# First row worked anew, squares moved by one write and one read, and the gates of a unit's two experts spread by one transfer

## Chip, cores and metric

The kernel runs on one core of a Trainium2 chip. The metric is device time in microseconds (us) for the whole program.

## What is computed

Sixteen rows (batch entries) of 1024 tokens with 256 features go through a layer norm, and to the input are added one causal attention head and a mixture of 16 experts of which each token takes the 4 with the highest sigmoid gate. Everything is 32-bit.

```python
xn = _layernorm(x)                                   # x: (16, 1024, 256)
# attention
q, k, v = xn @ Wq, xn @ Wk, xn @ Wv                  # 256 -> 256
scores  = where(causal, q @ k.T / sqrt(256), -inf)
attn    = softmax(scores) @ v
# experts
probs   = sigmoid(xn @ expert_sel.T)                 # 16 experts
val, idx = top_k(probs, 4);  val = val / clip(val.sum(-1), 1e-9) * route_scale
hidden  = relu(xn @ keys[e])                         # 256 -> 64 for each expert
ffn     = sum over the chosen e of val[e] * (hidden @ values[e])
out     = x + attn + ffn
```

## The kernel before

Each 32-bit factor is split into a high part (float32r) and a low part, the rest; a product is then three matmuls (high by high, high by low, low by high). ScalarE rounds the high parts, VectorE and GpSimd make the low ones. The query and key weights are multiplied once, so that scores are `(xn A) xn^T`. The product of tokens and `keys` is done by a scheme of 7 block products for each of 4 groups (`P`, letters below), with sums of the token halves (`F`, `FH`, `FL`) and of the weight blocks (`up_sums`).

For each row there are 8 query tiles (0 to 7) and 16 units (0 to 15). A unit is one pair of experts (128 hidden features) for one half of the tokens (512). For it the gates of its two experts must lie in SBUF, spread over partitions: partitions 0 to 63 hold the gate of the first expert for the 512 tokens, 64 times the same line, and partitions 64 to 127 that of the second. The gates of a row come from a chain on VectorE (`choose`, parts C0 to C3), are turned by TensorE (`G`), and SyncE writes them to DRAM (`write_gates`, `GW`) and waits until they have landed. For each unit SyncE then spreads two lines of it (`spread_gates`, `GS`) into one of four buffers `gates[:, n]`. Unit u can be loaded once unit u-4 has been scaled by its gates (`h_ready`).

Transposes of normalised inputs and of probabilities are made in two steps. VectorE turns 32x32 squares in place (`turn_squares`, `turn_prob`), and DMAs by way of DRAM (`square_scratch`) move the squares to their places: `squares_out` writes, one transfer for each band of 32 partitions, `squares_back` reads. For the probabilities of tile i these are `PW` and `PR`, for half h of the next row's input `TW` and `TR`. A write must have landed before its read is issued. The exponential (`exponential`, L634) writes the probabilities in the order in which the squares are turned, and `round_prob` and `prob_low` make the high and low parts of the turned ones, for the attention product (`attend`, L1074 to L1076).

The order of all work is written out by hand as tokens: `FRONT` and `FIRST` for row 0, `ROW` for the others and `LAST` for row 15. Each engine walks the same list and does the kinds of work that are its own, in that order, so that its queue is strictly in order; a `+` marks work for the next row and a `-` for the row before. SyncE does `GW`, `GS`, `TW`, `TR`, `PW`, `PR`. ScalarE issues the loads of the input (`XL`), of the residual (`XR`) and the output stores (`RS`) on a queue of its own. In row 0 SyncE loads weights first, then the residual of row 0, writes row 0's gates and spreads the first four units before it walks the list.

Of the kernel before, what the change touches and what calls it, by code (L numbers as in the profile page):

```python
# [19 lines left out]
P = 128  # L20
F32 = mybir.dt.float32
F32R = mybir.dt.float32r
ALU = mybir.AluOpType
# [11 lines left out]
TOK = 512  # L35
# [8 lines left out]
FRONT = """  # L44
T0 T1 N3 N2 X0 X1 XS V1 V3 T3 T2 V2 V0 F B0 B1 V7 V6 B2 V5 V4 C0 C1 B3 C2 FH2 C3 B4 B5 Q3 B6 B7 Q1 Q0 G B8 FL2
"""
FIRST = """
Q2 FH1 FH3 FL1 FH4 FL3 FL4 S0 S1 XL+ E0 I0 P01 P02 Z0 P06 W0 TP0 E1 U0 S2 I1 P05 H0 O0 P07 L0 Y0 Z1 TP1 P03 PW0 U1
U2 H1 S3 PR0 P04 PW1 PH0 L1 J0 M+04 D0 P11 H2 U3 PL0 K1 GS4 PR1 L2 D1 P16 D2 E2 H3 N+1 I2 N+0 Z2 GS5 P12 L3 A0 TP2
W1 TV+0 U4 PH1 PL1 GS6 E3 P15 P17 D3 M+48 PW2 TW+0 H4 L4 A1 I3 O1 Z3 Y1 P13 U5 TP3 S4 U6 GS7 PR2 H5 PH2 PL2 L5 D4  # L50
GS8 PW3 GS9 H6 P14 D5 J1 L6 P21 K2 U7 GS10 D6 P26 E4 P22 H7 N+3 TR+0 N+2 W2 I4 Z4 TV+1 L7 U8 A2 PR3 P25 PH3 H8 TW+1
TP4 TH+0 PL3 O2 L8 S5 PW4 E5 TL+0 I5 D7 P27 TR+1 P23 U9 PR4 Z5 Y2 H9 TP5 U10 A3 PH4 TH+1 L9 S6 P24 D8 J2 GS11 PL4
U11 D9 P31 H10 H11 GS12 K3 L10 D10 PW5 L11 GS13 P36 E6 TL+1 I6 GS14 W3 F+ V+3 V+0 P32 P35 U12 FH+2 FL+2 Z6 V+2 TP6
V+1 D11 H12 O3 FH+1 L12 P37 FL+1 V+7 Y3 V+6 FH+3 P33 U13 FL+3 V+5 V+4 C+0 P34 A4 C+1 H13 U14 PR5 C+2 D12 L13 GS15
FH+4 PH5 PL5 FL+4 J3 XL++ H14 S7 L14 PW6 D13 C+3 A5 D14 E7 U15 PR6 G+ GW+ I7 PH6 H15 L15 PL6 R2 Z7 TP7 GS+0 Q+1 Q+0
RS2 D15 PW7 A6 R0 GS+1 GS+2 R1 RS0 GS+3 RS1
"""
# [23 lines left out]
def pieces(text, r):  # L81

    work = []
    for token in text.split():
        kind = token.rstrip("0123456789+-")
        rest = token[len(kind):]
        at = r + rest.count("+") - rest.count("-")
        number = rest.lstrip("+-")
        if kind in ("X", "B"):
# [128 lines left out]
def build(nc, x, xs, wqt, wkt, wvs, keys, values, route, ident_dram, mask_dram, out):  # L218
    ctx = ExitStack()
    with ctx:  # L220
# [160 lines left out]
        experts_hi = sem("experts_hi")  # L381
        experts_lo = sem("experts_lo")
        stats_done = sem("stats_done")
        aggr_done = sem("aggr_done")
# [63 lines left out]
        def _(sp):  # L448
            def load_ahead(n, tiles, into):
                sp.dma_start(xp[:, tiles], one_row(rows, n)[:, tiles]).then_inc(into, 16)  # L450

            def load_residual(n, k):
                pair = slice(2 * k, 2 * k + 2)
                sp.dma_start(xres[:, pair], one_row(rows, n)[:, pair]).then_inc(xres_in[k], 16)

            def spread_gates(r, u):

                g, n = u // 4, u % 4
                tok = slice(HALF_OF[n] * TOK, (HALF_OF[n] + 1) * TOK)
                for half in range(2):  # L460
                    e = 2 * (g + (4 * (n // 2))) + half
                    src = gate_dram[r % 2][e:e + 1, tok]
                    sp.dma_start(gates[half * ES:(half + 1) * ES, n],  # L463
                                 src.to_broadcast([ES, TOK])).then_inc(gates_in[n], 16)

            def next_gates(r, u):

                sp.wait_ge(h_ready, NU * r + u - 3)
                spread_gates(r, u)
# [37 lines left out]
            def input_back(r, h):  # L507
                sp.wait_ge(x_left[h], 16 * BANDS * r)
                squares_back(xp_half(h), NT, 2 + h, x_back[h])
# [5 lines left out]
            def prob_back(r, i):  # L515
                sp.wait_ge(p_left[i % 2], 16 * BANDS * (HALF * r + i // 2 + 1))
                squares_back(prob[:, i % 2, 0:(i + 1) * P], i + 1, i % 2, p_back[i % 2])

            sp.wait_ge(experts_lo, 5)
            for k in range(NBLK):  # L520
                load_residual(0, k)
            write_gates(0)
            sp.wait_ge(w_lo, 2)
            sp.wait_ge(experts_lo, FACTORS)
            for u in range(4):
                spread_gates(0, u)
            for step in WORK:
# [18 lines left out]
        def _(pool):  # L546
# [18 lines left out]
            inverse_deviation(0, 1)  # L565
            weight_low(2, flat(a_lo), a_raw, flat(a_hi))
            pool.wait_ge(up_in, 16)
            pool.wait_ge(a_full, DC)
            for n, (to, a, b, op) in enumerate(up_sums):
                if n > 1:  # L570
                    pool.wait_ge(weight_sums, n)
                nc.gpsimd.tensor_tensor(to, a, b, op).then_inc(weight_sums, 1)
            for n in range(PIECES):
                experts_low(n)
# [16 lines left out]
        def _(act):  # L591
# [34 lines left out]
            def exponential(r, i):  # L626
                n, banks = key_split(i)
                act.wait_ge(max_ready, NT * r + i + 1)
                if r == 0 and i == 0:
                    act.wait_ge(experts_lo, 2)  # L630
                if r or i > 1:
                    act.wait_ge(p_low, NT * r + i - 1)
                squares = lambda a, order: a.rearrange(f"p ({order} k) -> p g b k", b=BANDS, k=SQUARE)
                nc.scalar.activation(squares(prob[:, i % 2, 0:n * banks], "b g"), squares(scores_of(r, i), "g b"), ACT.Exp,  # L634
                                     bias=neg_max[:, i:i + 1],
                                     accum_out=row_sum[:, i:i + 1]).then_inc(exp_done, 1)
# [12 lines left out]
            def round_experts(n):  # L649
                _, hi, src = piece(n)  # L650
                if n >= FACTORS:
                    act.wait_ge(dn_in[n - FACTORS], 16)
                elif n in (2, 3, 4):
# [18 lines left out]
            def keep_sum(r, g):  # L672

                act.wait_ge(products, product_done(r, g, 6))
                if r or g:
                    act.wait_ge(sum21, GROUPS * r + g)
                copy(kept[:, 0], sums).then_inc(sum_kept, 1)
# [19 lines left out]
            def next_residual(r, k):  # L697

                wait_apart(act, stored[k], 16 * r, passed)
                pair = slice(2 * k, 2 * k + 2)  # L700
                act.dma_start(xres[:, pair], one_row(rows, r)[:, pair]).then_inc(xres_in[k], 16)
# [44 lines left out]
        def _(dve):  # L746
# [105 lines left out]
            def take_gates(job):  # L852
                r = job[1]
                dve.wait_ge(ring_full, job_done(*job))
                nc.vector.tensor_copy(gate_t[:], bank_of(job)[:, 0:P]).then_inc(ring_free, 1)

            def gated(r, u):

# [7 lines left out]
                else:  # L866
                    dve.wait_ge(sum21, GROUPS * r + g + 1)
                dve.wait_ge(gates_in[n], 32 * (GROUPS * r + g + 1))
                nc.vector.scalar_tensor_tensor(  # L869
# [77 lines left out]
            for step in WORK:  # L947
# [27 lines left out]
                elif kind == "G":  # L975
                    take_gates(step)
                elif kind == "F":
                    form_sums(step[1])
# [9 lines left out]
        def _(pe):  # L988
# [91 lines left out]
            def product(r, g, n):  # L1080
# [12 lines left out]
                to, opens = (chain if n in (1, 2, 4, 7) else sums), n in (1, 7)  # L1093
                if n == 1:
# [3 lines left out]
                    if r == 0 and g == 0:  # L1098
                        pe.wait_ge(experts_lo, PIECES)
                elif n == 2:  # L1100
# [24 lines left out]
            def down(r, u):  # L1125

                g, n = u // 4, u % 4
                hc, half, piece = g + (4 * (n // 2)), HALF_OF[n], ("D", r, u)
                pe.wait_ge(h_low_odd if u % 2 else h_low, (NU * r + u) // 2 + 1)
                for b in range(2):  # L1130
# [71 lines left out]
```

## Time and profile before

| | us |
|---|---|
| median of 3 runs | 1346.44 (1344.71 to 1348.46) |
| profiled execution | 1339.3 |
| its span, first to last instruction | 1337.3 |
| TensorE busy | 1300.1 (97%) |
| VectorE busy | 1162.6 (87%) |
| ScalarE busy | 701.5 (52%) |
| GpSimd busy | 237.3 (18%) |

The profile is one execution. Busy time of TensorE is the union of matmuls whose ends are modelled, so that a high share doesn't mean full rate. Waits are inferred from semaphores. Lines are those of the kernel before.

### The profile page before, as it was taken

Reading aid. Unit: us, or ns where it says so; the run is one execution under the profiler, and the core shown is the slowest. Engines: PE = TensorE matmul, PEld = TensorE weight load, DVE = VectorE, ACT = ScalarE, POOL = GpSimd, SP = SyncE. Lnnn points to the kernel's source line nnn. Section 1 sums busy time; section 2 is a strip of 40 time slices with the busy share of each in tenths; the row PEclk is TensorE's granted clock in tenths of the full one; section 3 lists DMA queues with packets and bytes.
Section 4 is the critical chain, followed back from the end, with each engine's and each line's share of the span. In section 5 each row is a group of like instructions: output and inputs, shape, how many; then the busy total and the mean of one; then the engine's idle time right before and its main releaser. Section 6 shows DMA issues by size and latency. Waiting matters only on the chain.

```text
span 1337.3 us, 24636 instructions
## 1 busy us (share of the span) xinstructions
PE 1300.1 (97%) x8491; PEld 1196.1 (89%) x8491; DVE 1162.6 (87%) x2594; ACT 701.5 (52%) x1424; POOL 237.3 (18%) x179
## 2 busy tenths in 40 slices
PE   5799999999999999999999999999999999999998
PEld 4698998989989899998989989899898999989998
DVE  7898998989989898898989989899898988989765
ACT  4464554645546455554645645455464555546453
POOL 5311211111120121211112111111211211111011
PEclk8899999999999999999999999999999999999999
DMA  3465646556565666655566466664656666566545
GB/s 129 149 188 164 189 138 194 165 181 192 147 191 153 185 184 188 185 160 175 164 196 191 141 186 181 178 190 149 193 151 186 184 188 184 159 181 176 151 142 155
DMA packets 199676, 230.14 MB, mean 172 GB/s; under 512 B 48256, under 2 KB 148608, under 8 KB 199552
## 3 DMA queue, kind: packets, MB, share of 16 engines
q1 hardware_dynamic: 161744, 180.33, 46.7%
q10 hardware_dynamic: 37808, 48.24, 11.2%
q8 instruction: 68, 1.11, 0.4%
q14 instruction: 56, 0.46, 0.1%
HBM read 157.17 MB, written 71.30 MB: 171 GB/s over the span
## 4 chain that ended last, share of the span: by engine, by line
PE 77%; DMA 9%; SPq 6%; DVE 5%; ACT 1%; issue 1%; POOL 0%; ACTq 0%; DVEq 0%
PE ps_acc L1140 8%; PE ps_acc L1142 8%; PE ps_acc L1138 8%; PE ps L993 7%; PE ps L995 7%; PE ps L994 7%; PE ps L1117 7%; PE ps L1118 6%; PE ps L1119 6%; DMA prob<-square_scratch 5%; PE ps_acc L1074 4%; SPq L463 4%; PE ps_acc L1075 4%; PE ps_acc L1076 4%; SPq L497 2%; DMA gate_scratch<-plus_space 1%
## 5 line engine op out<-in xcount | busy, mean ns | idle before, releaser
L579 POOL TENSOR_TENSOR h_lo<-hid,h_hi 128x512 fp32r<-128x512 f32 x128 | 181.6, 1419 | 966.7 <-ACT h_hi L593 966.7
L1142 PE MATMUL ps_acc<-dn_hi,h_lo 128*128 128x256 f32 x1024 | 289.5, 283 | 0.0
L1140 PE MATMUL ps_acc<-dn_lo,h_hi 128*128 128x256 f32 x1024 | 289.4, 283 | 0.0
L1138 PE MATMUL ps_acc<-dn_hi,h_hi 128*128 128x256 f32 x1024 | 289.1, 282 | 0.2 <-DVE h_lo L875 0.2
L593 ACT ACTIVATE h_hi<-hid 128x512 fp32r<-128x512 f32 x256 | 160.6, 628 | 137.3 <-DVE hid L869 74.5
L1138 PEld LDWEIGHTS ps_acc<-dn_hi,h_hi 128*128 128x128 f32 x1024 | 195.2, 191 | 8.1 <-DVE h_lo L875 0.8
L1140 PEld LDWEIGHTS ps_acc<-dn_lo,h_hi 128*128 128x128 f32 x1024 | 195.5, 191 | 6.2
L1142 PEld LDWEIGHTS ps_acc<-dn_hi,h_lo 128*128 128x128 f32 x1024 | 195.5, 191 | 0.0
L1074 PE MATMUL ps_acc<-v_hi,pt_hi 128*128 128x256 f32 x576 | 163.8, 284 | 8.2 <-DVE pt_lo L849 8.2
L1076 PE MATMUL ps_acc<-v_hi,pt_lo 128*128 128x256 f32 x576 | 162.6, 282 | 0.0
L1075 PE MATMUL ps_acc<-v_lo,pt_hi 128*128 128x256 f32 x576 | 162.6, 282 | 0.0
L634 ACT ACTIVATE prob<-ps,neg_max 128x128 f32<-128x128 f32 (+7 forms) x128 | 94.6, 739 | 78.2 <-DVE neg_max L898 48.7
L993 PE MATMUL ps<-xt_hi,q_hi 128*128 128x512 f32 (+4 forms) x384 | 131.2, 342 | 0.0
L994 PE MATMUL ps<-xt_lo,q_hi 128*128 128x512 f32 (+4 forms) x384 | 131.1, 341 | 0.0
L995 PE MATMUL ps<-xt_hi,q_lo 128*128 128x512 f32 (+4 forms) x384 | 131.0, 341 | 0.0
L849 DVE TENSOR_TENSOR pt_lo<-prob,pt_hi 128x128 fp32r<-128x128 f32 (+7 forms) x128 | 99.1, 775 | 30.6 <-ACT pt_hi L593 28.4
L869 DVE SCALAR_TENSOR_TENSOR hid<-ps,gates 128x512 f32<-128x512 f32 x128 | 87.9, 686 | 42.5 <-PE ps L1119 41.9
L1074 PEld LDWEIGHTS ps_acc<-v_hi,pt_hi 128*128 128x128 f32 x576 | 109.7, 190 | 16.7 <-DVE pt_lo L849 13.6
L593 ACT ACTIVATE pt_hi<-prob 128x128 fp32r<-128x128 f32 (+7 forms) x128 | 87.1, 680 | 66.6 <-DMA prob<-square_scratch 44.9
L641 ACT ACTIVATE prob<-prob,row_inv 128x128 f32<-128x128 f32 (+7 forms) x128 | 99.0, 774 | 37.9 <-DVE row_inv L890 37.9
L845 DVE STREAM_TRANSPOSE prob<-prob 128x128 f32<-128x128 f32 (+7 forms) x128 | 99.0, 773 | 20.5 <-ACT prob L641 17.8
L869 DVE SCALAR_TENSOR_TENSOR hid<-hid,gates 128x512 f32<-128x512 f32 x128 | 115.6, 903 | 0.8 <-DMA gates<-gate_scratch 0.5
(125 smaller groups left out, 3101.9 us busy)
## 6 DMA issues: line engine op xcount, KB each, us to landing
gates<-gate_scratch SPq DMA_DIRECT2D x512, 128.0 KB, 3.4
out<-xres ACTq DMA_DIRECT2D x64, 256.0 KB, 4.2
xp<-in_xs ACTq DMA_DIRECT2D x15, 1024.0 KB, 4.8
square_scratch<-xp SPq DMA_DIRECT2D x120, 128.0 KB, 2.3
xp<-square_scratch SPq DMA_DIRECT2D x30, 512.0 KB, 5.3
xres<-in_x ACTq DMA_DIRECT2D x60, 256.0 KB, 3.2
square_scratch<-prob SPq DMA_DIRECT2D x64, 128.0 KB, 3.3
prob<-square_scratch SPq DMA_DIRECT2D x16, 512.0 KB, 5.5
```

The costliest lines, as they stand in the source:

```text
L579: nc.gpsimd.tensor_tensor(h_lo[:, 1], hid[:, 1], h_hi[:, 1].bitcast(F32), ALU.subtract).then_inc(h_low_odd, 1)
L593: return nc.scalar.activation(to, of, ACT.Copy)
L869: nc.vector.scalar_tensor_tensor(out=hid[:, u % 2], in0=(chain, sums, hid[:, 0], hid[:, 1])[n], scalar=0.0, in1=gates[:, n], op0=ALU.max, ...
L993: nc.tensor.matmul(out_ap, s_hi, m_hi, start=(m == 0), stop=False)
L994: nc.tensor.matmul(out_ap, s_hi, m_lo, start=False, stop=False)
L995: ins = nc.tensor.matmul(out_ap, s_lo, m_hi, start=False, stop=(m == n - 1))
L1074: nc.tensor.matmul(to, hi, v_h, start=opens and kt == 0, stop=False, skip_group_check=True)
L1075: nc.tensor.matmul(to, hi, v_l, start=False, stop=False, skip_group_check=True)
L1076: ins = nc.tensor.matmul(to, lo, v_h, start=False, stop=closes and kt == i, skip_group_check=True)
L1138: nc.tensor.matmul(to, hi, dn_hi[:, hc], start=opens and t == 0, stop=False, skip_group_check=True)
L1140: nc.tensor.matmul(to, hi, dn_lo[:, hc], start=False, stop=False, skip_group_check=True)
L1142: ins = nc.tensor.matmul(to, lo, dn_hi[:, hc], start=False, stop=closes, skip_group_check=True)
```

## The change

Three edits. In the first one, the order of row 0 (`FRONT`, `FIRST`) is new. The writing of row 0's gates and its first four spreads become tokens of that order (`GW`, `GS0` to `GS3`), the residual loads of row 0 too (`XR`, on ScalarE's queue). GpSimd makes the low parts of the experts' up weights alone; the low parts of the down weights (`values`) go to VectorE (`BL7`, `BL8`). A group's products wait for just those weight parts that they use, and the down products for `values_lo`.

In the second, `squares_out` is one transfer of whole partition rows, and `squares_back` reads four pieces for each partition. To make this give the same transposes, the key order within the squares changes: the exponential reads scores with a step of four elements, and the input `xs` is laid out accordingly on its way to the chip.

In the third, `spread_gates` issues one transfer for both experts of a unit.

```diff
 def spread_gates(r, u):
-    for half in range(2):
-        e = 2 * (g + (4 * (n // 2))) + half
-        src = gate_dram[r % 2][e:e + 1, tok]
-        sp.dma_start(gates[half * ES:(half + 1) * ES, n],
-                     src.to_broadcast([ES, TOK])).then_inc(gates_in[n], 16)
+    e = 2 * (g + (4 * (n // 2)))
+    src = gate_dram[r % 2][e:e + 2, tok].unsqueeze(1).to_broadcast([2, ES, TOK])
+    sp.dma_start(gates[:, n], src).then_inc(gates_in[n], 16)
 def squares_out(of, tiles, slot, into):
-    there = square_dram[slot, 0:P * P * tiles].rearrange("(b i a m) -> a i b m", b=BANDS, i=SQUARE, a=BANDS)
-    for a in range(BANDS):
-        band = slice(a * SQUARE, (a + 1) * SQUARE)
-        sp.dma_start(there[a], of[band].rearrange("i (b m) -> i b m", b=BANDS)).then_inc(into, 16)
+    there = square_dram[slot, 0:P * P * tiles].rearrange("(p m) -> p m", p=P)
+    sp.dma_start(there, of).then_inc(into, 16)
 def squares_back(to, tiles, slot, into):
-    sp.dma_start(to, square_dram[slot, 0:P * P * tiles].rearrange("(p m) -> p m", p=P)).then_inc(into, 16)
+    there = square_dram[slot, 0:P * P * tiles].rearrange("(a p m) -> p a m", a=BANDS, p=P)
+    sp.dma_start(to.rearrange("p (a m) -> p a m", a=BANDS), there).then_inc(into, 16)
 def exponential(r, i):
-    squares = lambda a, order: a.rearrange(f"p ({order} k) -> p g b k", b=BANDS, k=SQUARE)
-    nc.scalar.activation(squares(prob[:, i % 2, 0:n * banks], "b g"), squares(scores_of(r, i), "g b"), ACT.Exp, ...
+    squares = lambda a, order: a.rearrange(f"p ({order}) -> p g b k", b=BANDS, k=SQUARE)
+    nc.scalar.activation(squares(prob[:, i % 2, 0:n * banks], "b g k"), squares(scores_of(r, i), "g k b"), ACT.Exp, ...
 ...
-for n in range(PIECES):
+for n in range(FACTORS):
     experts_low(n)
 ...
+def values_low(n):
+    lo, hi, src = piece(n)
+    dve.wait_ge(values_hi, n - FACTORS + 1)
+    nc.vector.tensor_tensor(lo, src, hi.bitcast(F32), ALU.subtract).then_inc(values_lo, 1)
```

## Rows read from the trace of the kernel before

**Rows 1.** Busy time of the page: us (share of the span) xinstructions.
```profile
PE 1300.1 (97%) x8491; PEld 1196.1 (89%) x8491; DVE 1162.6 (87%) x2594; ACT 701.5 (52%) x1424; POOL 237.3 (18%) x179
```

**Rows 2.** Waits of TensorE, longest first: us in total, times, longest us.
```profile
PE ps L1018 <- DVE xp L773: 10.4, 2, 9.5
PE ps_acc L1074 <- DVE pt_lo L849: 8.2, 11, 1.4
PE ps_acc L1033 <- DVE logit_space L931: 4.8, 1, 4.8
PE ps L993 <- DVE v_lo L791: 3.4, 1, 3.4
PE ps L1117 <- ACT ps L593: 3.2, 5, 1.4
PE ps L1117 <- DVE hid L869: 1.3, 1, 1.3
```

**Rows 3.** Stretches: length, busy us of each engine, PEclk, DMA share, GB/s.
```profile
27.00:39.00 12.00, 7.20 (x20) 5.38 (x20) 10.36 (x36) 5.38 (x9) 11.49 (x8) 0.64 0.27 88
39.00:45.00 6.00, 6.00 (x25) 5.20 (x26) 4.69 (x10) 2.15 (x4) 0.00 (x0) 0.65 0.18 56
...
765.60:846.70 81.10, 80.51 (x531) 74.19 (x530) 72.39 (x163) 43.17 (x89) 13.44 (x10) 1.00 0.60 176
```

**Rows 4.** DMA of the whole span: packets and queues (share of 16 engines).
```profile
DMA packets 199676, 230.14 MB, mean 172 GB/s; under 512 B 48256, under 2 KB 148608, under 8 KB 199552
...
q1 hardware_dynamic: 161744, 180.33, 46.7%
q10 hardware_dynamic: 37808, 48.24, 11.2%
```

**Rows 5.** DMA issues: KB each, median us from issue to landing.
```profile
gates<-gate_scratch SPq DMA_DIRECT2D x512, 128.0 KB, 3.4
out<-xres ACTq DMA_DIRECT2D x64, 256.0 KB, 4.2
xp<-in_xs ACTq DMA_DIRECT2D x15, 1024.0 KB, 4.8
...
xres<-in_x ACTq DMA_DIRECT2D x60, 256.0 KB, 3.2
square_scratch<-prob SPq DMA_DIRECT2D x64, 128.0 KB, 3.3
prob<-square_scratch SPq DMA_DIRECT2D x16, 512.0 KB, 5.5
```

**Rows 6.** DMA from 749.5 to 755 us, 40 slices: busy tenths, GB/s.
```profile
DMA  9679999994245569987599999999985412210000
GB/s 209 127 216 276 343 380 440 380 380 179 89 134 164 119 186 209 224 224 149 223 365 365 469 395 402 350 372 350 291 224 134 89 30 75 75 60 0 0 0 0
```

**Rows 7.** Gate transfers (L463, min/median/max ns to issue) and waits before L869.
```profile
L463 SPq DMA_DIRECT2D gates<-gate_scratch x512: 444/596/1967, 42.4 to 1314.0; - x171
```
```profile
  DMA gates<-gate_scratch: 0.5, 1
```

**Rows 8.** SyncE's issues at a row's end: start us, us.
```profile
767.91 2.37 SPq L463 DMA_DIRECT2D gates<-gate_scratch  x4
770.32 2.07 SPq L497 DMA_DIRECT2D square_scratch<-prob  x4
772.43 4.08 SPq L463 DMA_DIRECT2D gates<-gate_scratch  x4
```

**Rows 9.** The chain that ended last, the same stretch: start us, us.
```profile
766.25 1.57 DMA gate_scratch<-plus_space
...
770.32 0.58 SPq L497
770.95 0.43 SPq L497
...
776.56 6.01 DMA prob<-square_scratch
782.59 1.07 ACT pt_hi L593
783.69 1.24 DVE pt_lo L849
784.97 0.39 PE ps_acc L1074
```

**Rows 10.** Groups: count, busy us, mean ns, idle before; exponential, and VectorE operations.
```profile
L634 ACT ACTIVATE prob<-ps,neg_max 128x1024 f32<-128x1024 f32 x16 | 17.9, 1117 | 16.2 <-DVE neg_max L898 16.2
```
```profile
L931 DVE SCALAR_TENSOR_TENSOR logit_space<-plus_space,route_sb,gate_inv 128x128 f32<-128x128 f32 x16 | 9.0, 564 | 2.7 <-DVE gate_inv L930 2.7
L926 DVE TENSOR_TENSOR plus_space<-sel_prob,logit_space 128x128 f32<-128x128 f32 x16 | 8.7, 547 | 0.1
```

**Rows 11.** The page's costliest groups: all exponentials.
```profile
L634 ACT ACTIVATE prob<-ps,neg_max 128x128 f32<-128x128 f32 (+7 forms) x128 | 94.6, 739 | 78.2 <-DVE neg_max L898 48.7
```

More of the change, by code:

```diff
@@ L44 @@
 FRONT = """
-T0 T1 N3 N2 X0 X1 XS V1 V3 T3 T2 V2 V0 F B0 B1 V7 V6 B2 V5 V4 C0 C1 B3 C2 FH2 C3 B4 B5 Q3 B6 B7 Q1 Q0 G B8 FL2
+N3 T0 N2 X0 T1 X1 T3 XS T2 V0 V1 V7 F V4 B7 V6 V5 FH2 FL2 V3 V2 C0 C1 B0 B1 Q0 B2 Q1 B3 Q3 C2
 """
 FIRST = """
[L48 to L56, printed above, removed]
+B4 P01 C3 B5 FH1 S0 FH3 G FL1 B6 FL3 GW GS0 FH4 E0 P06 FL4 B8 XL+ P02 I0 GS1 Z0 S1 GS2 TP0 E1 BL7 I1 Q2 Z1 BL8 W0 S2
+U0 S3 TP1 PW0 H0 P05 O0 P07 L0 PR0 P03 Y0 PH0 U1 H1 GS3 U2 PL0 E2 D0 PW1 XR3 L1 H2 A0 P04 M+04 PR1 J0 I2 L2 U3 Z2
+TP2 D1 N+0 GS4 PH1 H3 PL1 N+1 P11 D2 TV+0 K1 XR1 P12 P16 PW2 L3 U4 XR0 E3 D3 GS5 W1 P15 A1 O1 M+48 GS6 P13 U5 P17
+PR2 H4 L4 H5 Y1 PH2 I3 L5 U6 TW+0 PL2 S4 D4 D5 GS7 Z3 P14 A2 H6 TP3 J1 TR+0 L6 P21 E4 GS8 GS9 N+2 I4 U7 K2 D6 N+3 Z4
+TP4 TV+1 PW3 PR3 GS10 P26 P22 PW4 TW+1 H7 U8 W2 S5 P25 P27 H8 GS11 O2 PH3 L7 PR4 TR+1 L8 GS12 Y2 D7 TH+0 PL3 P23 E5
+P24 D8 U9 U10 H9 H10 TL+0 L9 A3 J2 I5 L10 U11 PH4 Z5 S6 D9 PL4 TH+1 P31 D10 XR2 K3 E6 H11 TL+1 L11 P32 P36 U12 W3 F+
+V+5 I6 V+2 TP5 FH+2 P35 V+6 V+1 PW5 FL+2 GS13 V+3 H12 FH+1 L12 V+7 FL+1 O3 V+0 V+4 C+0 P37 D11 Z6 TP6 Y3 C+1 A4 PR5
+FH+3 FL+3 P33 PH5 U13 C+2 PL5 P34 PW6 S7 FH+4 H13 GS14 D12 FL+4 XL++ E7 GS15 A5 C+3 U14 L13 D13 J3 I7 U15 PR6 G+ GW+
+PH6 H14 GS+0 L14 Z7 TP7 H15 PL6 Q+0 Q+1 L15 PW7 D14 D15 R2 R0 R1 GS+1 GS+2 RS0 RS1 A6 GS+3 RS2
 """
@@ L382, in build @@
         experts_lo = sem("experts_lo")
+        values_hi = sem("values_hi")
+        values_lo = sem("values_lo")
         stats_done = sem("stats_done")
@@ L459, in spread_gates @@
                 tok = slice(HALF_OF[n] * TOK, (HALF_OF[n] + 1) * TOK)
-                for half in range(2):
-                    e = 2 * (g + (4 * (n // 2))) + half
-                    src = gate_dram[r % 2][e:e + 1, tok]
-                    sp.dma_start(gates[half * ES:(half + 1) * ES, n],
-                                 src.to_broadcast([ES, TOK])).then_inc(gates_in[n], 16)
-            def next_gates(r, u):
-                sp.wait_ge(h_ready, NU * r + u - 3)
+                e = 2 * (g + (4 * (n // 2)))
+                src = gate_dram[r % 2][e:e + 2, tok].unsqueeze(1).to_broadcast([2, ES, TOK])
+                sp.dma_start(gates[:, n], src).then_inc(gates_in[n], 16)
+            def next_gates(r, u):
+                if r == 0 and u < 4:
+                    sp.wait_ge(w_lo, 2)
+                    sp.wait_ge(experts_lo, FACTORS)
+                else:
+                    sp.wait_ge(h_ready, NU * r + u - 3)
                 spread_gates(r, u)
@@ L515, in prob_back @@
             def prob_back(r, i):
-                sp.wait_ge(p_left[i % 2], 16 * BANDS * (HALF * r + i // 2 + 1))
+                sp.wait_ge(p_left[i % 2], 16 * (HALF * r + i // 2 + 1))
                 squares_back(prob[:, i % 2, 0:(i + 1) * P], i + 1, i % 2, p_back[i % 2])
[L519 to L526, printed above, removed]
             for step in WORK:
@@ L571, in _ @@
                     pool.wait_ge(weight_sums, n)
+                if n == 2:
+                    weight_low(2, flat(a_lo), a_raw, flat(a_hi))
+                    pool.wait_ge(a_full, DC)
                 nc.gpsimd.tensor_tensor(to, a, b, op).then_inc(weight_sums, 1)
-            for n in range(PIECES):
+            for n in range(FACTORS):
                 experts_low(n)
@@ L632, in exponential @@
                     act.wait_ge(p_low, NT * r + i - 1)
-                squares = lambda a, order: a.rearrange(f"p ({order} k) -> p g b k", b=BANDS, k=SQUARE)
-                nc.scalar.activation(squares(prob[:, i % 2, 0:n * banks], "b g"), squares(scores_of(r, i), "g b"), ACT.Exp,
+                squares = lambda a, order: a.rearrange(f"p ({order}) -> p g b k", b=BANDS, k=SQUARE)
+                nc.scalar.activation(squares(prob[:, i % 2, 0:n * banks], "b g k"), squares(scores_of(r, i), "g k b"), ACT.Exp,
                                      bias=neg_max[:, i:i + 1],
@@ L652, in round_experts @@
                     act.wait_ge(dn_in[n - FACTORS], 16)
-                elif n in (2, 3, 4):
+                    copy(hi, src).then_inc(values_hi, 1)
+                    return
+                if n in (2, 3, 4):
                     act.wait_ge(up_in, 16)
@@ L674, in keep_sum @@
                 act.wait_ge(products, product_done(r, g, 6))
+                if r == 0 and g == 0:
+                    act.wait_ge(values_lo, 2)
                 if r or g:
@@ L697, in next_residual @@
             def next_residual(r, k):
-                wait_apart(act, stored[k], 16 * r, passed)
+                if r:
+                    wait_apart(act, stored[k], 16 * r, passed)
+                else:
+                    act.wait_ge(experts_lo, 5)
                 pair = slice(2 * k, 2 * k + 2)
@@ L867, in gated @@
                     dve.wait_ge(sum21, GROUPS * r + g + 1)
-                dve.wait_ge(gates_in[n], 32 * (GROUPS * r + g + 1))
+                if r == 0 and u == 0:
+                    dve.wait_ge(values_lo, 1)
+                dve.wait_ge(gates_in[n], 16 * (GROUPS * r + g + 1))
                 nc.vector.scalar_tensor_tensor(
@@ L976, in _ @@
                     take_gates(step)
+                elif kind == "BL":
+                    values_low(step[1])
                 elif kind == "F":
@@ L1093, in product @@
                 to, opens = (chain if n in (1, 2, 4, 7) else sums), n in (1, 7)
+                if r == 0 and g == 0:
+                    pe.wait_ge(experts_lo, left + 1)
                 if n == 1:
@@ L1128, in down @@
                 hc, half, piece = g + (4 * (n // 2)), HALF_OF[n], ("D", r, u)
+                if r == 0 and u < 4:
+                    pe.wait_ge(values_lo, u // 2 + 1)
                 pe.wait_ge(h_low_odd if u % 2 else h_low, (NU * r + u) // 2 + 1)
@@ L1181 @@
         "x": laid("L0_attn_x"),
-        "xs": laid("L0_attn_x").reshape(NB, 2, HALF, P, DC, BANDS, SQUARE).transpose(0, 1, 3, 5, 2, 4, 6),
+        "xs": laid("L0_attn_x").reshape(NB, 2, HALF, P, DC, SQUARE, BANDS).transpose(0, 1, 3, 6, 2, 4, 5),
         "wqt": laid("L0_attn_Wq").T,
```

11 lines of the change are left out of this document (2 added, 9 removed).

## The prediction

> **What bounds the kernel now.** I read the busy table first. TensorE is busy 97% of the span, VectorE 87%, ScalarE 52% [rows 1]. Then the waits of TensorE [rows 2]: the six longest come to 31.3 us, of which 10.4 is the wait for the first data and cannot go. The stretches [rows 3] place the rest. In the first row there is 4.8 us for the gates of row 0, 3.4 us for the last attention values, and a granted clock of 0.64 and 0.65 between 27 and 45 us, where 13.2 us of busy TensorE ran largely at the lower of its two levels (1.2 against 2.4 GHz). In a row of the steady part TensorE is busy 80.51 of 81.10 us. What is left there is the wait of the attention product for the low part of the turned probabilities (L1074), 8.2 us in 11 rows. The chain around it [rows 9] ends with a read of squares that lands 6.01 us after its issue at 776.56, and SyncE's own issues [rows 8] say why that read starts late: between 767.91 and 776.56 it issued four gate transfers, four band writes and four more gate transfers, one after another.
>
> So TensorE sets the time, and the whole reserve of this kernel is about 20 us. The transfers are under it: the gates made VectorE wait 0.5 us in 256 units [rows 7]. The question for this change is whether they stay under it.
>
> **The change, part by part.** (a) First row worked anew. It can give back the 4.8 and 3.4 us [rows 2] and part of the lower clock: 13.2 busy us at 0.645 would be 8.5 at full rate [rows 3], 4.7 us. Upper bound 12.9 us; lower bound 0, as new orders may only move a wait. Where it is paid, what is late next is the weights' low parts on GpSimd and VectorE.
>
> (b) Squares: four band writes become one, with one read as before. 24 of 40 SyncE issues a row around the probabilities and 6 around the input go, at 0.43 to 0.58 us each [rows 9]; both transfers still begin with a dimension of 128. Writes now go in whole partition rows, and the read takes four pieces for each partition, so as many small packets move as before, on the other side. I put the transfer's own cost at nothing: it trades 512 packets out and 128 back for 128 out and 512 back. The bounds are the landings of the two, 3.3 us and 5.5 us [rows 5], each of which could take the other's time. The gain is at most the 8.2 us of L1074.
>
> (c) The exponential now reads PSUM with a step of four elements. No ScalarE row here has such a read. The nearest rows are two VectorE operations on 128x128, one with a stepped write (564 ns) and one without (547) [rows 10]: 3% more. If it doubled, the largest (1117 ns) would cost 1.1 us more in the chain of L1074 and 94.6 us in all on ScalarE [rows 11], which idles 48% of the span. I take nothing; end to end it is 0 to 16 us.
>
> (d) Gates: two transfers of 64 partitions become one of 128. SyncE saves 256 issues of 0.6 us [rows 7], off the path except in that stretch. But the source changes its shape. Before, each source is one gate row repeated 64 times: its first dimension counts 64. Now it counts 2 (experts), then 64 (copies), then 512. The trace tells how a transfer is shared out: queue 10 holds 37808 packets [rows 4], and its transfers [rows 5] are 64 outputs and 60 residual loads of 256 packets and 15 input loads of 256, that is 35584; the other 2224 are 16 for each of the 139 transfers. Each was split sixteen ways and closed by sixteen engines, and in each the first dimension is 128. If the split goes along the first dimension, which is the natural thing for a machine that walks a pattern, the new source can only be cut into two shares, 64 packets of 2 KB each, on two of the sixteen engines. No transfer of this trace has a first dimension under 16, so the rows bound the price and don't decide it.
>
> Lower end: sixteen shares, 16 KB each, as now (two of 8 KB): landing 3.4 us [rows 5], hidden. Upper end: two shares of 131072 bytes. The rate of one engine is read in two places. In the nine slices of 0.14 us from 752.25 us with 90% or more [rows 6] the sixteen moved 291 to 469 GB/s, mean 373, which is 23.3 GB/s for each, or 24.5 while busy at a share of 95%: 131072 B / 24.5 GB/s = 5.35 us. Over the whole run queue 1 moved 180.33 MB in 46.7% of 16 engines' 1337.3 us [rows 4]: 18.0 GB/s, 7.3 us. I take 5.5 us, near the fast end, as fourteen engines would be lightly loaded beside the two.
>
> I take the two shares, since the pattern in the diff decides it for me: nothing in it gives the splitter a first dimension that sixteen divides. Taken so, the gates alone ask more than the old kernel's whole span of those two engines: 256 units x 5.5 us = 1408 us.
>
> The Trainium skill's page "DMA: Bandwidth & Descriptors", section "Rules for kernel authors", speaks against this part of the change: an outermost dimension of fewer than 16, "e.g. a leading zero-stride broadcast of c copies", confines the whole transfer to as many engines. No run shown so far has such a transfer; by that rule (c = 2 here) the forecast is the narrow one, and without it the wide rival below.
>
> **The sum.** The two engines also carry a sixteenth of all else. Busy share is 46.7 + 11.2% of 1337.3 us = 774 us per engine [rows 4]; the gates are 512 x 128 KB = 67.1 of 180.33 MB, so about 232 us of it; 542 us remain, or 404 at the faster rate. I take 500.
> Gates 1408 + rest 500 = 1908. Before the first gate transfer, at 42.4 us [rows 7], about 15 us of the rest is done: + 27. After the last (1314.0 us) come the last units and the output: + 23. At each row's end the gate rows are written and awaited (1.57 us, [rows 9]) with the queue of gates empty, and later units wait for TensorE: some 4 to 5 us a row, + 70. A row then lasts some 124 us. In all 2028 us against the profiled execution's 1339.3. That execution lies 7 us (0.5%) under the median of 1346.44, so I predict **2030 us**, slower by 51%. The gains of (a) and (b) vanish in it, since TensorE would then wait for gates in each unit.
>
> The bounds of this case: all at the fast rate with no idle time, 1370 + 404 + 27 + 23 = 1824; all at 18.0 GB/s, 1861 + 542 + 27 + 23 + 70 = 2523. Two more costs pull upward. Squares and gates share SyncE's queue, so a write and a read of squares each stand behind a gate share of 5.5 us; and a TensorE that pauses may be granted the lower clock, as it was between 27 and 45 us.
>
> **The rivals.** *Wide gates, faster.* The merged transfer is split sixteen ways after all, by its destination's 128 partitions. Its place is the same transfer, its price a landing of 3.4 to about 4.2 us (the 256 KB rows of [rows 5]), and it decides wherever that stays under the lead of four units that SyncE has. For it: every transfer so far was split in sixteen. Against it: every one so far had a first dimension that sixteen divides. Then (a) brings 6 to 13 us, (b) and the shorter SyncE queue 4 to 8: 1346 - 14 = 1332 us (1325 to 1337). This is the other sign.
> *Two shares on changing engines.* If the two engines change from transfer to transfer, the load evens out and only the landing grows, to some 8 us. Units are spaced by 81.1 / 16 = 5.1 us with four ahead, so it would be hidden: about 1340 us. Nothing in the rows says which engines take a share.
> *Wide gates, and the exponential pays.* With (c) at twice the time, the chain into L1074 grows by 1.1 us in each of 15 rows and eats the gain of (b); with a first row that gives nothing, 1346 + 16 = 1362 us; with one that gives 13, 1349.
> *The change doesn't do what it says*: four pieces per partition could make the read of squares longer by the difference of its two landings, 2.2 us; that is in the 1362.
>
> **How the numbers follow.** Two shares on fixed engines 0.85; wide gates and faster 0.10; changing engines 0.02, of which half is within 0.3%; wide with a slow exponential or read 0.03, of which 0.02 slower and 0.01 within. A change of 0.3% (4 us) is about what a measurement of this kernel can tell. So faster 0.11, same 0.02, slower 0.87. The range must hold 0.8, so nearly all of the first case: 1830 to 2400 us leaves out about 0.05 of it, the part above 2400, besides the 0.15 of the others.
>
> **What would show it.** Two shares: the packet count falls from 199676 to 184412 (gates 512 x 80 to 256 x 130, squares out 632 x 144 to 158 x 144, squares back 158 x 144 to 158 x 528); with sixteen shares it would be 187996. A gate transfer lands 8 us or more after its issue, VectorE's scaling by gates (L869) waits for DMA in most units, TensorE's busy share falls to about two thirds, and GB/s falls with no slice near full DMA share. The steady row lasts 115 to 140 us. (a): the 4.8 us wait before the first gate transpose shortens. (c): the 128x1024 exponential still takes about 1.1 us. The prediction is wrong if gate transfers land in under 5 us.

## The result, and the profile of the changed kernel

| | before | changed |
|---|---|---|
| median of 4 runs, us | 1345.58 (1344.15 to 1348.46) | 1911.73 (1910.14 to 1914.45) |
| profiled execution and its span, us | 1339.30, 1337.3 | 1914.45, 1912.6 |

The changed kernel takes 1.421 times as long (95%: 1.4185 to 1.4234). The page of the changed kernel, against [rows 1, 4, 5]: busy time, granted clock in forty slices, packets and queues, the chain's shares by engine, and some DMA issues (KB each, median us from issue to landing).

```profile
PE 1437.7 (75%) x8491; PEld 1305.0 (68%) x8491; DVE 1174.3 (61%) x2596; ACT 696.6 (36%) x1424; POOL 227.5 (12%) x177
...
PEclk9788798888979889797988988889788897989888
...
DMA packets 184407, 230.04 MB, mean 120 GB/s; under 512 B 32992, under 2 KB 133344, under 8 KB 184288
...
q1 hardware_dynamic: 145392, 179.22, 27.6%
q10 hardware_dynamic: 38896, 49.29, 7.9%
...
DMA 69%; PE 11%; SPq 9%; DVE 6%; issue 2%; ACT 2%; ACTq 0%; DVEq 0%; POOL 0%
...
gates<-gate_scratch SPq DMA_DIRECT2D x256, 256.0 KB
...
square_scratch<-prob SPq DMA_DIRECT2D x16, 512.0 KB, 15.5
prob<-square_scratch SPq DMA_DIRECT2D x16, 512.0 KB, 12.0
```

By these averages nothing is full: TensorE fell from 97% to 75%, and the DMA queues from 58% of sixteen engines to 36%. Yet DMA makes up 69% of the chain. The rows of squares say which: a write that took 3.3 us (one band of four, 128 KB) and a read that took 5.5 [rows 5] now take 15.5 (all 512 KB) and 12.0. For the gates the page prints no landing at all. A mean over sixteen engines hides this fault; a stretch shows it. DMA between 48 and 56 us, forty slices of 0.2 us (busy tenths, GB/s), when little but gates is under way:

```profile
DMA  1111111111111111118411111111111111111111
GB/s 51 51 51 51 51 51 51 51 51 51 51 51 51 51 51 51 51 51 261 121 59 51 51 51 51 51 51 51 51 51 51 51 51 51 51 51 51 51 51 51
```

A constant 51 GB/s at one tenth of the engines fits two of sixteen, 25.5 GB/s each. One gate transfer of 262144 bytes, half on each engine, then takes 131072 / 25.5 GB/s = 5.14 us. The spike belongs to a 64 KB write of squares: above the 51 GB/s its three slices hold 57.6 KB, and 14 of 16 shares of that write are 57.3.

SyncE's issues of that time (start us, us), the operations that scale by these gates, with the wait before each, and the write in the chain (start us, us to landing):

```profile
40.87 5.22 SPq L460 DMA_DIRECT2D gates<-gate_scratch  x3
46.14 4.96 SPq L495 DMA_DIRECT2D square_scratch<-prob  x1
```
```profile
49.67 0.69 DVE L875 SCALAR_TENSOR_TENSOR hid<-ps,gates 128x512 f32<-128x512 f32 x1 [3.96 <-DMA gates<-gate_scratch]
...
54.76 0.69 DVE L875 SCALAR_TENSOR_TENSOR hid<-ps,gates 128x512 f32<-128x512 f32 x1 [1.71 <-DMA gates<-gate_scratch]
...
59.88 0.69 DVE L875 SCALAR_TENSOR_TENSOR hid<-hid,gates 128x512 f32<-128x512 f32 x1 [4.42 <-DMA gates<-gate_scratch]
```
```profile
46.14 13.84 DMA square_scratch<-prob
```

Three gate transfers are queued, and they land one after another, 5.09 and 5.12 us apart, while fourteen shares of the write that was issued behind them pass. So the queue does not hold later transfers back as such; the gate transfers follow each other because they use the same two engines. The write lands at 59.98 us, right after the last gate: its two other shares stood behind the gates.

TensorE's waits, against [rows 2]; then what the gate scaling waits for (us, times); then SyncE's issues from 1090 us (start, us), against [rows 8], and the chain of that stretch, against [rows 9]:

```profile
PE ps_acc L1082 <- DVE pt_lo L848: 250.0, 30, 16.3
PE ps L1125 <- ACT kept L585: 75.9, 16, 13.8
PE ps L1125 <- DVE v_lo L790: 37.1, 14, 4.5
...
PE ps L1041 <- DVE logit_space L937: 3.0, 1, 3.0
```
```profile
  DMA gates<-gate_scratch: 110.7, 47
```
```profile
1091.96 1.05 SPq L460 DMA_DIRECT2D gates<-gate_scratch  x2
1093.06 3.15 SPq L495 DMA_DIRECT2D square_scratch<-prob  x1
1096.25 9.02 SPq L460 DMA_DIRECT2D gates<-gate_scratch  x2
1108.65 1.78 SPq L500 DMA_DIRECT2D prob<-square_scratch  x1
```
```profile
1093.06 15.58 DMA square_scratch<-prob
...
1112.99 13.94 DMA square_scratch<-prob
```

The largest loss is not a wait for gates. It is the attention product waiting for turned probabilities (L1082, the L1074 of before): 8.2 us have become 250.0. Their squares are written right behind two gate transfers, and the write lands 15.58 us after its issue; the two gate shares ahead of it are 10.3 us. Two gate issues after it hold SyncE for 9.02 us instead of some 1.2.

How long a row lasts can be read from the write of the gate rows, once a row (first and last start, us). Before it runs from 40.7 to 1252.2, 80.8 us a row; in the changed kernel 116.4:

```profile
L473 SPq DMA_DIRECT2D gate_scratch<-plus_space x16: 332/332/343, 37.7 to 1783.4; - x16
```

### The profile page after: what moved, and what is told of

Read it like the earlier page. It is cut to its first block, busy times and chain, and to the rows that moved or that the text cites. A ratio compares the mean times of both kernels' runs of the same rounds, so it can differ in the third digit from the quotient of the medians.

```text
span 1912.6 us, 23915 instructions
## 1 busy us (share of the span) xinstructions
PE 1437.7 (75%) x8491; PEld 1305.0 (68%) x8491; DVE 1174.3 (61%) x2596; ACT 696.6 (36%) x1424; POOL 227.5 (12%) x177
## 2 busy tenths in 40 slices
DMA packets 184407, 230.04 MB, mean 120 GB/s; under 512 B 32992, under 2 KB 133344, under 8 KB 184288
## 4 chain that ended last, share of the span: by engine, by line
DMA 69%; PE 11%; SPq 9%; DVE 6%; issue 2%; ACT 2%; ACTq 0%; DVEq 0%; POOL 0%
DMA square_scratch<-prob 53%; DMA prob<-square_scratch 12%; SPq L460 6%; SPq L500 2%; DVE hid L875 2%; DMA gate_scratch<-plus_space 2%; PE ps L1125 1%; PE ps_acc L1148 1%; PE ps_acc L1150 1%; PE ps_acc L1152 1%; DMA gates<-gate_scratch 1%; PE ps L1126 1%; PE ps L1127 1%; PE ps_acc L1082 1%; ACT pt_hi L585 1%
## 5 line engine op out<-in xcount | busy, mean ns | idle before, releaser
L1082 PE MATMUL ps_acc<-v_hi,pt_hi 128*128 128x256 f32 x576 | 187.7, 326 | 250.1 <-DVE pt_lo L848 250.0
L1082 PEld LDWEIGHTS ps_acc<-v_hi,pt_hi 128*128 128x128 f32 x576 | 131.3, 228 | 265.7 <-DVE pt_lo L848 263.1
L1148 PEld LDWEIGHTS ps_acc<-dn_hi,h_hi 128*128 128x128 f32 x1024 | 215.5, 210 | 20.7 <-DVE h_lo L881 11.9
L1150 PEld LDWEIGHTS ps_acc<-dn_lo,h_hi 128*128 128x128 f32 x1024 | 215.0, 210 | 7.8
L1125 PE MATMUL ps<-ts_hi,up_hi 128*128 128x512 f32 x256 | 116.8, 456 | 126.3 <-ACT kept L585 62.0
L585 ACT ACTIVATE h_hi<-hid 128x512 fp32r<-128x512 f32 x256 | 160.1, 626 | 116.4 <-DVE hid L875 95.5
L1083 PE MATMUL ps_acc<-v_lo,pt_hi 128*128 128x256 f32 x576 | 183.0, 318 | 0.0
L1084 PE MATMUL ps_acc<-v_hi,pt_lo 128*128 128x256 f32 x576 | 183.0, 318 | 0.0
L1125 PEld LDWEIGHTS ps<-ts_hi,up_hi 128*128 128x128 f32 x256 | 52.5, 205 | 144.8 <-ACT kept L585 67.8
L1125 PE MATMUL ps<-xt_hi,up_hi 128*128 128x512 f32 x193 | 83.7, 434 | 66.5 <-DVE v_lo L790 37.1
L1083 PEld LDWEIGHTS ps_acc<-v_lo,pt_hi 128*128 128x128 f32 x576 | 131.5, 228 | 2.5
## 6 DMA issues: line engine op xcount, KB each, us to landing
square_scratch<-prob SPq DMA_DIRECT2D x16, 512.0 KB, 15.5
```

The lines of the kernel that those rows point to most:

```text
L585: return nc.scalar.activation(to, of, ACT.Copy)
L1082: nc.tensor.matmul(to, hi, v_h, start=opens and kt == 0, stop=False, skip_group_check=True)
L1083: nc.tensor.matmul(to, hi, v_l, start=False, stop=False, skip_group_check=True)
L1084: ins = nc.tensor.matmul(to, lo, v_h, start=False, stop=closes and kt == i, skip_group_check=True)
L1125: nc.tensor.matmul(into, a_h, right[0], start=first, stop=False, skip_group_check=True)
L1148: nc.tensor.matmul(to, hi, dn_hi[:, hc], start=opens and t == 0, stop=False, skip_group_check=True)
```

## The experiments

The theory: the merged transfer lands on two fixed engines, and everything that shares them is late. The rivals: another part of the change does it, or two engines are merely full, or VectorE waits for its gates.

**e1, two transfers.** The changed kernel with the old gate transfers, so (a), (b) and (c) alone.

```diff
-                e = 2 * (g + (4 * (n // 2)))
-                src = gate_dram[r % 2][e:e + 2, tok].unsqueeze(1).to_broadcast([2, ES, TOK])
-                sp.dma_start(gates[:, n], src).then_inc(gates_in[n], 16)
+                for half in range(2):
+                    e = 2 * (g + (4 * (n // 2))) + half
+                    src = gate_dram[r % 2][e:e + 1, tok]
+                    sp.dma_start(gates[half * ES:(half + 1) * ES, n],
+                                 src.to_broadcast([ES, TOK])).then_inc(gates_in[n], 16)
...
```

> The changed kernel with the gates spread by two transfers of 64 partitions again, all else kept. Theory (the merged gate transfer runs on two DMA engines and is the whole loss): 1325 to 1340 us, about 1332, the wide rival of the prediction; gate transfers land in 3 to 4 us again and TensorE is busy over 96% of the span. Rival (the moves of squares by one write and one read are what slowed, since their landings rose most in the changed kernel's profile): stays far above, 1600 to 1900 us. Small question left in the first case: the kernel before is at 1345.6, so 4 us or less of difference would mean that the first row and the squares bring nothing.

Measured: 1318.53 us, 0.9816 of before (0.9799 to 0.9833), below the expected range. Write and read of 512 KB of squares land in 3.8 and 6.1 us here. **e2, merged only**, is the other half: the kernel before with the new transfer and nothing else (the same edit backwards).

> The kernel before with only the gates merged into one transfer, its source counting 2, 64, 512. Theory: the two engines alone set the time, 1880 to 1980 us, a little above the changed kernel, as SyncE keeps its four band writes. Rival (merging needs the new squares or the new first row to hurt): within 1340 to 1400 us.

Measured: 1908.73 us, 1.4209 (1.4169 to 1.4248), against 1911.73 for the whole change. So the merged gates alone make the loss. The rest of the change is a gain of 25 us (e1), and beside the merged gates nothing is left of it. e2 still writes its squares in four bands, and loses as much: the band writes land in 5.1 us where they took 3.3.

**e3, copies first.** One transfer, with copies (64) as the first dimension and experts (2) behind it; the host lays out keys and values in the matching order of partitions.

```diff
-                src = gate_dram[r % 2][e:e + 2, tok].unsqueeze(1).to_broadcast([2, ES, TOK])
+                src = gate_dram[r % 2][e:e + 2, tok].unsqueeze(0).to_broadcast([ES, 2, TOK])
...
-        "keys": laid("L0_ffn_keys").transpose(1, 0, 2).reshape(D, HID),
-        "values": laid("L0_ffn_values").reshape(HID, D),
+        "keys": laid("L0_ffn_keys").reshape(NE // 2, 2, D, ES).transpose(2, 0, 3, 1).reshape(D, HID),
+        "values": laid("L0_ffn_values").reshape(NE // 2, 2, ES, D).transpose(0, 2, 1, 3).reshape(HID, D),
```

> The changed kernel with one gate transfer for each unit, but its source counts 64 copies first, then 2 experts, then 512. Partition 2c + j then holds expert j, and the hidden features of a pair of experts are interleaved in the same way where the weights are laid out. Same bytes, same 128 packets. Theory (the share count follows the first dimension): sixteen shares, 1322 to 1338 us, level with the run that spreads by two transfers or up to 5 us under it. Rival (a merged transfer of both experts is slow as such, or repeated reads of one line of DRAM by one transfer are): 1850 to 1920 us.

Measured: 1317.44 us, 0.9807 (0.979 to 0.9824), again below the expected range. **e4, four shares**, has a first dimension of four; its 256 KB are as many, but they are not the unit's gates, so its output is wrong.

```diff
-                e = 2 * (g + (4 * (n // 2)))
-                src = gate_dram[r % 2][e:e + 2, tok].unsqueeze(1).to_broadcast([2, ES, TOK])
+                e = min(2 * (g + (4 * (n // 2))), NE - 4)
+                src = gate_dram[r % 2][e:e + 4, tok].unsqueeze(1).to_broadcast([4, P // 4, TOK])
```

> The changed kernel with a gate source that counts 4 gate rows, 32 copies, 512: four experts' rows instead of two, so the gates are not those of the unit and the output is wrong; the bytes and packets are the same. Theory (shares by the first dimension, and throughput of the engines that hold the shares): four engines with 32 packets each, 2.6 to 2.8 us a unit, 42 to 45 us a row, with some 30 us of other transfers 72 to 75 us, under the 81 us that TensorE needs: 1330 to 1400 us. Rival (any merged or any partial spread is as slow as the measured one): about 1900 us. Second rival (the delay for each transfer counts, not saturation: half the delay of the measured loss of 566 us): about 1620 us.

Measured: 1458.17 us, 1.0855 (1.0822 to 1.0887). The pages of e3 and then e4, packets and three issues:

```profile
DMA packets 187991, 230.05 MB, mean 175 GB/s; under 512 B 36576, under 2 KB 136928, under 8 KB 187872
...
gates<-gate_scratch SPq DMA_DIRECT2D x256, 256.0 KB, 3.6
...
square_scratch<-prob SPq DMA_DIRECT2D x16, 512.0 KB, 4.5
prob<-square_scratch SPq DMA_DIRECT2D x16, 512.0 KB, 5.5
```
```profile
DMA packets 184919, 230.04 MB, mean 158 GB/s; under 512 B 33504, under 2 KB 133856, under 8 KB 184800
...
gates<-gate_scratch SPq DMA_DIRECT2D x256, 256.0 KB
...
square_scratch<-prob SPq DMA_DIRECT2D x16, 512.0 KB, 9.3
```

The same bytes by the same number of issues from the same queue, and the first dimension differs. The packets count the shares. By the count in the prediction, each share ends in one small packet; against the changed kernel e4 has 512 more, 256 x 2, and e3 has 3584 more, 256 x 14: so 2, 4 and 16 shares for first dimensions 2, 4 and 64. The price follows: 1911.73, 1458.17, 1317.44 us. But e4 also says that full engines are not the whole cause. At 25.5 GB/s a share of 64 KB takes 2.57 us, and 16 of them 41 us. With some 31 us of all else (a sixteenth of the rest, the sum's estimate of 500 us over 16 rows) that is about 72 us of a row that lasts 80 with wide gates. So the four engines are not full by this estimate; still it lost 140 us, and 75.5 us of waits for turned probabilities stand where e3 has 1.7. **e5 and e6** look at that: half or three quarters of the units (gate slots n below 2, or below 3) use the merged transfer, the others two wide ones.

```diff
+                if n < 2:                      # e6: n < 3
+                    e = 2 * (g + (4 * (n // 2)))
+                    src = gate_dram[r % 2][e:e + 2, tok].unsqueeze(1).to_broadcast([2, ES, TOK])
+                    sp.dma_start(gates[:, n], src).then_inc(gates_in[n], 16)
+                    return
...
-                dve.wait_ge(gates_in[n], 16 * (GROUPS * r + g + 1))
+                dve.wait_ge(gates_in[n], (16 if n < 2 else 32) * (GROUPS * r + g + 1))
```

> The changed kernel in which two of four units (n = 0, 1) keep the merged gate transfer with two shares and the other two use two transfers of 64 partitions. The two engines then carry 8 x 5.3 us of gate shares a row, about 3 us of the other gates and some 31 us of the rest: 76 us, under the 80 us that a row takes without the merged transfer (1318.5 us in all). Saturation alone: 1320 to 1340 us. Saturation plus standing in line (squares behind gate shares, as it must have been with four shares, which took 1458 us at a load of about 75 us): 1400 to 1500 us. Rival (each merged transfer delays its unit by a fixed amount, half of the measured loss of 593 us): about 1615 us.

> The same with three of four units merged. Load of the two engines: 12 x 5.3 + 1.5 + 31 = 96 us a row, above TensorE's 80: saturation gives a floor of 16 x 96 + some 55 us for start and end = about 1590 us, and standing in line up to 100 us more. Rival (fixed delay for each merged transfer): 1318 + 0.75 x 593 = about 1763 us.

Measured: 1581.72 us (1.1778, 1.1744 to 1.1813) and 1724.31 us (1.284, 1.2798 to 1.2883). With e1 and the changed kernel as ends, each merged transfer costs 263.2 / 128 = 2.06 us up to the half, 142.6 / 64 = 2.23 in the third quarter, 187.4 / 64 = 2.93 in the last. With engines that are simply full there would be a flat part and then a climb. In e5 the two engines hold some 41 us of merged gates, 5 of wide gates and 31 of all else in a row of 80, about 77: by this estimate just under their limit, and the loss is already 263 us. In e5 a fixed price for each merged transfer comes nearest (1615 against 1581.72), and standing in line (1400 to 1500) was too low. In e6 the time lies between the two, 34 us above the one and 39 below the other. The price is not a fixed one, and no run here has fewer than half of its transfers merged, so a flat part below that is not excluded. SyncE's waits in e5, then the same line of e1 (us, times, longest):

```profile
SPq L507 <- DMA square_scratch<-prob: 643.4, 127, 11.5
```
```profile
SPq L502 <- DMA square_scratch<-prob: 108.7, 70, 3.9
```

With half the units merged nearly every read of squares (127 of 128) has to wait for its write, where 70 of 128 did in e1, and for three times as long on average (5.1 us against 1.6).

**e7 and e8, another queue.** The changed kernel and e4, with their gate transfers issued by ScalarE, so that the squares no longer stand behind gates in SyncE's order of issues.

```diff
-                sp.dma_start(gates[:, n], src).then_inc(gates_in[n], 16)
+                act.dma_start(gates[:, n], src).then_inc(gates_in[n], 16)
...
+                act.wait_ge(scratch_in, 16 * (r + 1))
```

> The changed kernel with its merged gate transfers issued by ScalarE at the same places of the order, so that squares (SyncE's queue) no longer stand behind gate shares in one queue. The load of the two engines is the same. Saturation theory: 1880 to 1960 us, no gain. Rival (the order within SyncE's queue makes the loss, not the amount of work): 1400 to 1550 us.

> The kernel of four shares (gate source of 4 rows x 32 copies, so the gates and the output are wrong) with its gate transfers issued by ScalarE. With four shares the engines are not full (about 75 of 88 us a row), and that run took 1458 us. If the excess over 1318 us comes from squares standing behind gate shares in SyncE's queue: 1320 to 1380 us. Rival (sharing an engine costs the same whichever queue the gates come from, or ScalarE's issues cost what is gained): 1430 us or more.

Measured: 2055.07 us (1.5303, 1.5259 to 1.5348) and 1549.65 us (1.154, 1.1506 to 1.1573), both slower than with SyncE. ScalarE's waits in e7, then its gate issues (ns: min, median, max), and a row of its page:

```profile
ACT h_hi L566 <- DVE hid L876: 362.4, 129, 8.2
ACT ps L566 <- issue: 241.9, 15, 17.0
```
```profile
L689 ACTq DMA_DIRECT2D gates<-gate_scratch x256: 488/509/7274, 39.6 to 2031.0; - x128
```
```profile
square_scratch<-prob SPq DMA_DIRECT2D x16, 512.0 KB, 7.2
```

The write of squares does land earlier (7.2 us instead of 15.5, against 3.8 in e1). But the gates now land later: VectorE's scaling waits for them 394.1 us in 114 units, where it was 110.7 in 47. And ScalarE itself stands still: 241.9 us ahead of 15 evictions of PSUM in which it waited for nothing that the profile shows, and gate issues of up to 7.27 us where the median is 0.51. Two things changed at once, so the pair doesn't decide how much of the loss comes from the order in SyncE's queue and how much from the shared engines as such. That stays open.

**e9, a spare transfer.** e3, plus a merged transfer of the narrow form in each unit that goes to a scratch in DRAM and that no engine but SyncE ever waits for.

```diff
...
+                away = NU * r + u
+                if away >= 4:
+                    sp.wait_ge(spare_in[n], 16 * (away // 4))
+                sp.dma_start(spare[n], gate_dram[r % 2][e:e + 2, tok].unsqueeze(1).to_broadcast([2, ES, TOK])).then_inc(spare_in[n], 16)
```

> The kernel with copies first (16 shares, 1317 us), and beside each of its gate transfers a second one of two shares, with the changed kernel's source (2, 64, 512), written to a spare place in DRAM that no engine reads. SyncE waits only for the spare transfer four units back. Theory (the two engines are filled and the squares' writes and reads, a sixteenth of which lies on them, come late): as slow as the changed kernel, 1880 to 2000 us, though no engine needs what the narrow transfer brings. Rival (the time goes because VectorE waits for the gates themselves): 1317 to 1400 us.

Measured: 2057.61 us, 1.5329 (1.5281 to 1.5377). TensorE's first wait in e9, what its gate scaling waits for, and two rows of its page:

```profile
PE ps_acc L1090 <- DVE pt_lo L856: 315.2, 35, 18.9
```
```profile
  DMA gates<-gate_scratch: 20.5, 9
```
```profile
gates<-gate_scratch SPq DMA_DIRECT2D x256, 256.0 KB, 8.5
...
square_scratch<-prob SPq DMA_DIRECT2D x16, 512.0 KB, 15.5
```

Here the gates themselves are wide and make VectorE wait only 20.5 us, in 9 units; none of SyncE's seven longest waits is for the spare; and the kernel is 146 us slower than with narrow gates. So the rival that VectorE's wait for gates sets the time falls: the loss comes through the transfers that share two engines and SyncE's queue with the narrow one. The 146 us, which the expectation lacked, have a likely source that no run parts off: the wide gates add eight packets of 2 KB to each of the two engines per unit, 256 x 16384 B / 25.5 GB/s = 164 us.

**e10 and e11** part the gain of e1. e10 is the kernel before with the squares' transfers, the exponential's order and the input's layout of the change; e11 is e1 with those three undone.

```diff
-                there = square_dram[slot, 0:P * P * tiles].rearrange("(b i a m) -> a i b m", b=BANDS, i=SQUARE, a=BANDS)
-                for a in range(BANDS):
-                    band = slice(a * SQUARE, (a + 1) * SQUARE)
-                    sp.dma_start(there[a], of[band].rearrange("i (b m) -> i b m", b=BANDS)).then_inc(into, 16)
+                there = square_dram[slot, 0:P * P * tiles].rearrange("(p m) -> p m", p=P)
+                sp.dma_start(there, of).then_inc(into, 16)
...
```

> The kernel before with only the squares changed: one write, a read of four pieces, the exponential's stepped read and the input laid out for it. With two gate transfers the rows of the steady part went from 81.2 to 80.1 us, 14 rows x 1.1 = 15 us. Theory (that is the squares' share, the wait of the attention product and the shorter queue of SyncE): 1326 to 1332 us against 1343. Rival (only the named wait of 8.2 us goes): 1335 us. Second rival (the stepped read or the read in pieces costs what is gained): 1341 us or more.

> The kernel before with only the new first row: four band writes and two gate transfers as before. Theory (its gain is what is left of the 25 us of the kernel with two gate transfers after the squares' 15): 1331 to 1337 us against 1343. Rival (the new order gains only with the shorter moves of squares, as its products come earlier than its probabilities): 1340 us or more.

Measured: 1323.19 us (0.9862, 0.9837 to 0.9887) and 1335.30 us (0.9947, 0.9927 to 0.9968). The gains of 19 and 7 us add up to 26, where e1 has 25, so no interplay of the parts shows. In e10 the wait for turned probabilities is nearly gone, and the one for the first gates stays; then e11, the other way round:

```profile
PE ps_acc L1032 <- DVE logit_space L930: 4.9, 1, 4.9
...
PE ps_acc L1073 <- DVE pt_lo L848: 0.5, 2, 0.4
```
```profile
PE ps L1044 <- DVE logit_space L940: 3.2, 2, 3.0
```

The stretch from 27 to 39 us of e10 and then of e11, columns as in [rows 3]: the first row worked anew keeps TensorE at a higher granted clock (0.64 against 0.90).

```profile
27.00:39.00 12.00, 7.15 (x20) 5.37 (x21) 10.36 (x35) 5.24 (x8) 11.31 (x8) 0.64 0.28 88
```
```profile
27.00:39.00 12.00, 8.22 (x35) 6.44 (x34) 10.06 (x44) 8.63 (x18) 8.78 (x7) 0.90 0.03 7
```

## Why the prediction was right, and where its steps missed

**(d), two shares on two engines: shown.** The packet counts of two and of sixteen shares had been worked out as 184412 and 187996; the changed kernel has 184407 and e3 187991. The Trainium skill's page "DMA: Bandwidth & Descriptors", section "Rules for kernel authors", says that an outermost dimension under sixteen confines a transfer to at most as many engines; the traces agree, with 2, 4 and 16 closing packets, two engines' worth of 51 GB/s, and the three times above. The stretch from 48 to 56 us also rules out the rival of changing engines: with three gate transfers queued it would have let them run at once, and they ran one after another at a constant 51 GB/s; its 1340 us did not come.

**The size.** The forecast was 2030 us, the sum 2028; the profiled execution has 1914.45. The mis-sized term is the rate: a share takes 5.14 us, not 5.5, which is 256 x 0.36 = 92 of the 114 us. The rest of the sum (500 + 27 + 23 + 70 = 620) would have to be 598. (The 404 us in its lower bound come to 412 at the 24.5 GB/s that it names, which does not touch the range.) A row lasts 116.4 us, in the range of 115 to 140 but under the 124 of the sum.

**How the loss travels: missed.** The prediction said that VectorE's scaling would wait for DMA in most units, and TensorE for gates in each; the scaling waits in 47 of 256, 110.7 us in all. The mechanism that it named only as an upward pull, that squares stand behind gate shares, is the main way: 250.0 us of waits behind the squares, and 53% of the chain on their writes alone. e4, and more narrowly e5, show that this begins before the engines are full by the estimate. A sum over the load of two engines gave nearly the right time for the changed kernel because there the engines were nearly full as well (1316 us of gates and some 500 of the rest, in 1914). For e4 and e5 such a sum gives no loss, so that the number fits is partly luck. Also missed: TensorE's busy share is 75% and not two thirds, since its matmuls grew longer at a mean granted clock of 0.876 (1437.7 us busy against 1300.1). That a gate lands 8 us or more after its issue holds where it can be read: the page prints no landing, but in row 0 the scaling of the first gate starts at 49.67 us, 8.8 after that gate's issue at 40.87, and the two behind it land later still.

**(a) and (b) vanish in the narrow case: right**, by e2 against the whole change, 3 us apart, though not for the reason given, a TensorE that waits for gates in each unit. **(b)'s gain "at most the 8.2 us" of L1074: wrong.** It is 19 us by e10. In the profiled executions, 16.5 us of span apart, 7.7 come from that wait, 2.3 net from other waits of TensorE (the 3.2 us of L1117 behind ScalarE [rows 2] are gone), and 6.3 from busy time (1300.1 to 1293.8). A wait's row was taken as the whole price of a late transfer. Why busy time fell as well is not shown. So the wide rival, 1325 to 1337 us, missed too: e3 gives 1317.44. **(a)**, 0 to 12.9 us, is 7 us by e11 (4 to 10); the first gate wait went from 4.8 to 3.2 us.

**(c), the stepped read of PSUM at no cost: right.** The largest exponential of the changed kernel (out<-in, shape, count, busy us, mean ns, idle), against [rows 10]:

```profile
L626 ACT ACTIVATE prob<-ps,neg_max 128x1024 f32<-128x1024 f32 x16 | 17.9, 1116 | 19.0 <-DVE neg_max L904 15.6 <-DVE ts_lo L809 3.3
```

1116 ns against 1117. **The squares' transfer at no cost of its own: right within a microsecond.** In e10 write and read land in 3.8 and 5.9 us, against 3.3 (a quarter of the bytes) and 5.5.

## What to carry to other kernels

Look at the first dimension of a transfer's source: 64 gave sixteen shares here, 4 gave four and 2 gave two, and a destination of 128 partitions did not help. Of a broadcast, put the copies first and reorder partitions on the host (e3, 1317.44 us, is faster than both kernels and level with two wide transfers). A narrow transfer is paid by everyone whose data shares its engines, and here before these were full by the estimate, so look at a stretch where it runs nearly alone, and at the landing of its neighbours, not at mean DMA share. The wait that a row names need not be the whole gain when it goes: it was 8.2 us here, and e10 gained 19.

## What was not expected of the hardware

One merged transfer in place of two wide ones brought nothing that can be measured: 1317.44 (e3) and 1318.53 us (e1), though SyncE issues 256 DMAs fewer. The section "Rules for kernel authors" named above of the Trainium skill advises one transfer of 128 partitions over two of its halves; these two runs show neither a gain nor a loss.

A narrow transfer that nobody reads costs no less than one that is needed (e9, 740 us over e3). And an engine that issues while transfers are late is itself held by its issues: two on SyncE took 9.02 us in the changed kernel, single ones on ScalarE up to 7.27 us in e7. Moving the issues away from the queue that suffered made the kernel slower (2055.07 us in e7 against 1911.73).
